# First two weight chunks in pieces between the samples' loads, and layer 3's bands turned after the first layer 2

## Chip, cores and metric

The kernel runs on one core of one Trainium2 chip. Its time is the device time of one execution in microseconds (us). The time before is the median of three executions. A profiled execution of the same kernel gives the trace that is read below; its times are counted from the start of its span. TensorE is PE in the rows, VectorE DVE, ScalarE ACT, GpSimd POOL and SyncE, which here only issues DMA transfers, SP.

## What is computed

Input `x` is 8 samples of 64 channels of 128 x 128, fp32. Four layers follow, each adding a function of the group-normalised `x` (32 groups of 2 channels) to `x`:

```
x = x + L0(gn(x))   # 3x3 convolutions and a dynamic 3x3 filter
x = x + L1(gn(x), weights1, refine_weights1)
x = x + L2(gn(x))   # depthwise 3x3, stencils summed with alpha
x = x + L3(gn(x))   # depthwise 9x9, one kernel K for all channels

# L1, with dht_2d a discrete Hartley transform, w of shape (64, 64, 32, 32)
x_ht = dht_2d(x)
out_ht = pad(einsum('bixy,ioxy->boxy', x_ht[:, :, :32, :32], w1))
x_refine = x * (abs(x - idht_2d(out_ht)) > 0.1)
out_ht = out_ht + pad(einsum('bixy,ioxy->boxy', dht_2d(x_refine)[:, :, :32, :32], w2))
return idht_2d(out_ht)
```

The two places of this document are the first `einsum` (the first mixing, its weights are `weights1`, 16 MB) and the start of layers 2 and 3.

## The kernel before

The program is a row of stages, each ending with a barrier of all engines: layer 0, `layer1_analyse`, `layer1_refine`, `layers2_and_3`. Inside a stage every engine has its own list of instructions, written out by hand and executed in order; semaphores (`wait_ge`, `then_inc`) tie them together. All large transfers stand on SP's queue.

**`layer1_analyse`** (L838 on) goes through the samples one after another. `X` holds two samples (`a_x`). SP loads a sample in 8 transfers of 512 KB (`load`, L910) as soon as PE has read the sample two before it (`rows_done`) and DVE has taken its statistics (`bn_done`). Samples 2 to 7 are loaded in a loop of three passes with two samples each; PE, DVE and ACT have loops of the same form. Per sample PE makes the transform of the rows (`forward_rows`, L732), with ACT copying out of PSUM (`a_t`), and of the columns of the sample before (`forward_columns`, L741). DVE makes the group statistics (L1024), PE sums them (L986), DVE and ACT work out scale and shift in a chain of small steps, and PE turns them into columns (`turn`, L975), after which DVE goes on with the next sample.

Then comes the mixing (class `Mixing`): 1024 modes in four chunks of 128. For every mode PE multiplies a 64 x 64 matrix of weights with the 8 samples (`multiply`, L811), 128 matrices of two halves in a chunk; the trace has 256 matmul records for a chunk, each with a weight load. DVE spreads the samples' values for a chunk (`spread`, L793, `a_hd`) and copies the results out of four PSUM banks (`take`, L826). `Mixing.load` (L769) brings a chunk of weights in two transfers of 2 MB, one per 64 partitions, in runs of 512 bytes. Chunk 0 and 1 have buffers of their own (`a_w`), chunk 2 takes the place of sample 6 in `X` (so it waits until that sample's rows are done), chunk 3 that of `a_t` (so it waits until the last columns are done). On SP all four stand behind the last sample's load. The same class serves the second mixing in `layer1_refine`, where the refining weights are loaded.

**`layers2_and_3`** runs layer 2 of sample b beside layer 3 of sample b - 1. For sample 0 there is no layer 3 beside it. Layer 2 of a sample: the inverse transform of layer 1 is added to `x`, then come statistics, chain (L653 to L670 on DVE, with one square root on ACT, `std`, L1640), normalising (ACT L1647 and L1654, POOL L1714), convolution (PE L1782), addition and statistics on DVE (L1879, L1867), and a second chain with a second square root for layer 3. Layer 3 multiplies with band matrices `B3` on PE (L1792). They are loaded by SP in 72 small transfers (`load_quad_bands`, L1422) into `B3R`, a place in `OW` (`s_ow`), and ACT reorders ("turns") them into `B3` (`s_b`, L1690). `B2H` and `B2L` are the bands of layer 2. In ACT's list the turning stands before the first square root, and PE waits for both of ACT's steps (`b_hi`) before its first convolution of layer 2.

Of the kernel before, what the change touches and what calls it, by code (L numbers as in the profile page):

```python
# [5 lines left out]
B, C, H, W = 8, 64, 128, 128  # L6
# [739 lines left out]
class Mixing:  # L746
# [4 lines left out]
    QM = 128  # L751
    CHUNKS = MODES // QM
    EIGHT = 8
    GROUPS = QM // F
    TURNS = F // EIGHT

# [6 lines left out]
        self.out_done = sem(f"{name}_out_done")  # L763
        self.stored = [sem(f"{name}_stored{q}") for q in range(self.CHUNKS)]

    def load(self, sp, weights, q):
        for half in range(2):
            x = F // 2 * half + 4 * q
            sp.dma_start(self.wt[q][C * half:C * half + C, :, :],  # L769
                         weights[:, :, x:x + 4, :].rearrange("i o x y -> i o (x y)")).then_inc(self.w_in[q], 16)  # L770

    def rows(self, dram, q):
        for j in range(self.GROUPS):
# [24 lines left out]

    def multiply(self, pe, q):
        s = q % 2  # L800
        pe.wait_ge(self.w_in[q], 32)
        pe.wait_ge(self.hd_done, q + 1)
        for n in range(self.TURNS):
            at = self.TURNS * q + n
            if at >= len(self.banks):
                pe.wait_ge(self.out_done, at - len(self.banks) + 1)
            bank = self.banks[at % len(self.banks)]
            for v in range(self.EIGHT):
                for j in range(self.GROUPS):
                    m = F * j + self.EIGHT * n + v  # L810
                    last = pe.matmul(bank[F * j:F * j + 2 * B, C * v:C * v + C], self.hd[:, s, m, :],  # L811
                                     self.wt[q][:, :, m], start=True, stop=True)
            last.then_inc(self.pe_done, 1)
# [16 lines left out]
def layer1_analyse(nc, t):  # L830
# [7 lines left out]
    with ExitStack() as ctx:  # L838
# [67 lines left out]
        @block.sync  # L906
        def _(sp):
            def load(b, s):
                for c in range(0, C, 8):
                    sp.dma_start(X[:, s, c:c + 8, :], x1[b, :, c:c + 8, :]).then_inc(x_in[s][c // 32], 16)  # L910

            load(0, 0)
            load(1, 1)
            with sp.Fori(1, B // 2) as bb:
                for s in range(2):

                    sp.wait_ge(rows_done, NT * (2 * bb + (s - 1)))
                    sp.wait_ge(bn_done, 2 * bb + (s - 1))
                    load(2 * bb + s, s)
            mix.load(sp, t.weights1, 0)  # L920
            mix.load(sp, t.weights1, 1)
            sp.wait_ge(rows_done, NT * (B - 1))
            sp.wait_ge(bn_done, B - 1)
            mix.load(sp, t.weights1, 2)
            sp.wait_ge(cols_done, B)
            mix.load(sp, t.weights1, 3)
            for q in range(mix.CHUNKS):
                mix.store(sp, t.o_ht, q)
            for q in range(mix.CHUNKS):
                sp.wait_ge(mix.stored[q], 16 * mix.GROUPS)  # L930
# [503 lines left out]
def layers2_and_3(nc, t):  # L1434
# [20 lines left out]
    with ExitStack() as ctx:  # L1455
# [181 lines left out]
        def _(act):  # L1637
# [34 lines left out]
            def body(b, s, here, before):  # L1672
                for q in range(NI):
                    if here:
                        act.wait_ge(icols_done, NI * b + (q + 1))
                        act.activation(ZH[:, q % RING_Z, :], pZ[q % 2][:, :], ACT.Copy).then_inc(zh_out, 1)
                    if before:
                        by_phase(b - 1, 1 - s, 1 + q // 4, range(2 * (q % 4), 2 * (q % 4) + 2))
                    if b > 1:
                        if q == 0:  # L1680
                            replace(act, b - 2, 1)
                        if q == 3:
                            store(act, b - 2, 2)
                        if q == 6:
                            store(act, b - 2, 3)
                if not before:
                    act.wait_ge(built, BUILT)
                    act.activation(B2H[:, :, :], B2[:, :, :], ACT.Copy).then_inc(b_hi, 1)
                    act.wait_ge(bands_in, BANDS)
                    act.activation(B3[:, :, :, :].rearrange("p a k m -> p (a k) m").rearrange("p k (o f) -> p k o f", f=PHASES),  # L1690
                                   B3R.rearrange("p a k m -> p (a k) m").rearrange("p k (f o) -> p k o f", f=PHASES),
                                   ACT.Copy).then_inc(b_hi, 1)
                if before:
                    by_phase(b - 1, 1 - s, 3, ALL)
                if here:
                    std(2, b)
                    act.wait_ge(scale_done[2], b + 1)
                    for q in range(NT):
                        normalised(b, s, q)
                    if before:  # L1700
                        store(act, b - 1, 1)
                        replace(act, b - 1, 0)
                    std(3, b)
                    by_phase(b, s, 0, ALL)

# [60 lines left out]
        def _(pe):  # L1766
# [43 lines left out]
                inverse_row_halves(pe, pR, ZH[:, n % RING_Z, :], ZL[:, n % RING_Z, :], inv_parts).then_inc(irows_done, 1)  # L1810

            def body(b, s, here, before):
                for n in range(NI):
                    if here:
                        rows(b, n)
# [10 lines left out]
                if here:  # L1826
                    if not before:
                        pe.wait_ge(b_lo, 1)
                        pe.wait_ge(b_hi, 2)
                    convolve2(b)  # L1830
                if before:
                    convolve3(b - 1, range(MID, MID + 2))
# [292 lines left out]
```

## Time and profile before

| | us |
|---|---|
| median of 3 executions | 3522.3 (3518.74 to 3523.03) |
| profiled execution | 3525.79 |
| its span | 3524.0 |
| PE busy | 3093.8 (88%) |
| DVE busy | 2690.0 (76%) |
| POOL busy | 2342.5 (66%) |
| ACT busy | 1639.6 (47%) |

"Busy" counts an engine's own instructions; a row of the trace names the line, the engine, the operation and what it writes and reads, with the busy time, and in brackets the idle time of the engine just before and what ended it ("issue": nothing that the profile shows). By the timeline `layer1_analyse` goes from 1937 to 2171, its mixing on PE from 2105.70 to 2163.86, `layer1_refine` from there to 2566, and `layers2_and_3` from there to the end.

### The profile page before, as it was taken

The page shows a single profiled execution, that of the slowest core. Times are in us where ns is not written, and L with a number is a line of the kernel's source. Part 1 is how long each engine was busy: PE and PEld are TensorE (multiplying, and loading weights), DVE is VectorE, ACT ScalarE, POOL GpSimd, SP SyncE. Part 2 cuts the span into 40 slices and gives each one's busy share as a digit, 9 for nine tenths or more (in the row PEclk, how much of TensorE's full clock was granted, in tenths as well). Part 3 has the DMA queues.
Part 4 walks back from the last instruction along what each step waited for, and adds up shares of the span by engine and source line. Part 5 has one row for each costly group of instructions (what it writes and reads, how often), then busy time and mean ns, then how long its engine had stood idle before and what let it go on. Part 6 is the DMA issues. An engine that isn't in the chain of part 4 may idle for free. (4 is left out here: it accounts for less than half of the span.)

```text
span 3524.0 us, 65875 instructions
## 1 busy us (share of the span) xinstructions
PE 3093.8 (88%) x24560; PEld 1946.3 (55%) x24560; DVE 2690.0 (76%) x4431; ACT 1639.6 (47%) x2872; POOL 2342.5 (66%) x1288
## 2 busy tenths in 40 slices
PE   3899999999999999999997765788628999999997
PEld 2455565555555655555554664666525555556552
DVE  1899989999999999999996773878446667665661
ACT  6445455454454554544431221778015544544551
POOL 1789989899899998998996000545024556655554
PEclk9999999999999999999999887999769999999998
DMA  6456455564554655544443799635833667767657
GB/s 144 96 133 149 117 147 128 125 154 123 130 147 119 154 130 134 141 113 113 121 116 81 280 218 221 165 112 142 147 101 100 153 163 184 178 165 184 170 134 192
DMA packets 626796, 513.03 MB, mean 146 GB/s; under 512 B 110848, under 2 KB 522304, under 8 KB 625728
## 3 DMA queue, kind: packets, MB, share of 16 engines
q1 hardware_dynamic: 578352, 472.47, 54.7%
q10 hardware_dynamic: 48144, 36.57, 3.5%
q8 instruction: 187, 3.06, 0.4%
q14 instruction: 113, 0.93, 0.1%
HBM read 258.27 MB, written 71.30 MB: 94 GB/s over the span
## 5 line engine op out<-in xcount | busy, mean ns | idle before, releaser
L272 POOL TENSOR_TENSOR c_pr<-c_pr 128x1024 f32<-128x1024 f32 x384 | 946.1, 2464 | 92.2 <-DVE c_pr L589 64.5
L489 PE MATMUL c_p<-c_y,w_hi 64*64 64x512 f32 x1024 | 528.4, 617 | 58.8 <-DVE c_pr L589 29.6
L589 DVE SCALAR_TENSOR_TENSOR c_pr<-c_p,b3p,c_x0o 128x512 f32<-128x512 f32 x640 | 474.3, 742 | 85.7 <-PE c_p L492 42.0
L492 PE MATMUL c_p<-c_ys,w_hi 64*64 64x512 f32 x1024 | 528.8, 618 | 0.0
L491 PE MATMUL c_p<-c_ys,w_hi 64*64 64x512 f32 x1024 | 528.8, 618 | 0.0
L490 PE MATMUL c_p<-c_y,w_hi 64*64 64x512 f32 x1024 | 528.7, 618 | 0.0
L598 DVE SCALAR_TENSOR_TENSOR c_py<-c_x0o,c_w,c_py 128x512 f32<-128x512 f32 x640 | 475.6, 743 | 13.7 <-ACT c_py L402 12.9
L1792 PE MATMUL s_pc<-s_gw,s_b 128*128 128x512 f32 x960 | 435.7, 605 | 12.4 <-DMA s_gw<-s_g 10.1
L1290 POOL TENSOR_TENSOR r_out<-r_x,r_out 128x1024 f32<-128x1024 f32 x64 | 154.1, 2407 | 412.5 <-DVE r_out L1359 412.4
L464 PE MATMUL c_pf<-c_th,wf_hi 128*128 128x512 f32 x768 | 356.8, 465 | 6.5 <-DVE c_out L609 5.6
L464 PE MATMUL c_p<-c_xh,w_hi 128*128 128x512 f32 x768 | 335.8, 437 | 10.5 <-POOL c_xl L298 8.8
L1733 POOL TENSOR_TENSOR s_x<-s_x,s_ob 128x512 f32<-128x512 f32 x128 | 196.1, 1561 | 207.6 <-DMA s_ob<-s_ow 207.6
L464 PE MATMUL c_p<-c_xl,w_hi 128*128 128x512 f32 x768 | 308.5, 402 | 0.0
L1792 PEld LDWEIGHTS s_pc<-s_gw,s_b 128*128 128x128 f32 x960 | 178.6, 191 | 232.8 <-issue 216.8
L464 PE MATMUL c_p<-c_xh,w_lo 128*128 128x512 f32 x768 | 307.0, 400 | 0.0
L464 PE MATMUL c_pf<-c_th,wf_lo 128*128 128x512 f32 x768 | 306.7, 399 | 0.0
L464 PE MATMUL c_pf<-c_tl,wf_hi 128*128 128x512 f32 x768 | 306.1, 399 | 0.0
L589 DVE SCALAR_TENSOR_TENSOR c_pr<-c_p,b3p,c_x0e 128x512 f32<-128x512 f32 x384 | 284.9, 742 | 27.0 <-PE c_p L492 27.0
L394 ACT ACTIVATE c_th<-c_to 128x650 fp32r<-128x650 f32 x128 | 95.6, 747 | 435.4 <-PE c_pf L464 413.7
L489 PEld LDWEIGHTS c_p<-c_y,w_hi 64*64 64x64 f32 x1024 | 105.9, 132 | 332.9 <-DVE c_pr L589 150.0
L598 DVE SCALAR_TENSOR_TENSOR c_py<-c_x0e,c_w,c_py 128x512 f32<-128x512 f32 x384 | 285.6, 744 | 0.2
L298 POOL TENSOR_TENSOR c_xl<-c_x,c_xh 128x650 fp32r<-128x650 f32 x128 | 220.6, 1724 | 93.5 <-ACT c_xh L418 93.3
(225 smaller groups left out, 7172.5 us busy)
## 6 DMA issues: line engine op xcount, KB each, us to landing
s_gw<-s_g SPq DMA_DIRECT2D x160, 272.0 KB, 5.4
c_x<-in_x_rows_dram SPq DMA_DIRECT2D x256, 160.0 KB, 3.4
c_x0o<-c_x0e SPq DMA_DIRECT2D x256, 130.0 KB, 3.6
c_xc<-in_x_dram SPq DMA_DIRECT2D x128, 256.0 KB, 4.5
c_ys<-c_y SPq DMA_DIRECT2D x256, 128.0 KB, 3.0
c_to<-c_te SPq DMA_DIRECT2D x256, 128.0 KB, 2.5
c_xr<-in_x_dram SPq DMA_DIRECT2D x256, 128.0 KB, 2.8
x<-c_out SPq DMA_DIRECT2D x256, 128.0 KB, 2.4
```

Source lines behind the costliest of these rows:

```text
L272: pool.tensor_tensor(PR[:, 2 * k:2 * k + 2, :], PR[:, 2 * k - 2:2 * k, :], PR[:, 2 * k:2 * k + 2, :], ALU.add).then_inc(add_done, 1)
L298: pool.tensor_tensor(XL[:, x.s, :, :], XT[:, x.s, :, :], XH[:, x.s, :, :], ALU.subtract).then_inc(xl_done, 1)
L464: ins = pe.matmul(psum[:, :], w[:, tap, :], x[:, s, d:d + SL, dx:dx + W], start=(n == 0), stop=(n == 17))
L489: pe.matmul(a[LO, :], w3[LO, k, LO], Y[LO, m.s, :], **both)
L490: pe.matmul(b[UP, :], w3[UP, k + 1, UP], Y[UP, m.s, :], **both)
L491: pe.matmul(a[UP, :], w3[LO, k, LO], YS[LO, m.s, :], **both)
L492: pe.matmul(b[LO, :], w3[UP, k + 1, UP], YS[UP, m.s, :], **both).then_inc(w3_done, 2)
L589: dve.scalar_tensor_tensor(rows(PR[:, k, :] if k < 8 else PL[:, m.s, :]), rows(p3[(9 * m.n + k) % 4][:, :]), t.b3p[:, bass.ds(m.b, 1), k], ...
L598: dve.scalar_tensor_tensor(y, shifted(d, k), w1[:, k:k + 1], y, ALU.mult, ALU.add)\
L1290: pool.tensor_tensor(d, pairs(s1, n), d, ALU.subtract).then_inc(diff_done, 1)
L1733: ins = pool.tensor_tensor(x, x, OB[:, g % 2, :, c:c + CT, :].rearrange("p f c j -> p c j f"), ALU.add)
L1792: ins = pe.matmul(pC[u % 3][:, :], B3[:, kind, quad, :], GW[:, strip_of(u)[1], :, quad:quad + QUADS], start=(quad == 0), stop=(quad == 2))
```

## The change

Two edits. First, `Mixing.load` brings a chunk in 8 pieces of 512 KB (16 output channels for 64 partitions each), and the semaphore target becomes 128. In `layer1_analyse` SP's loop is written out, and two pieces stand behind each sample's load: the 16 pieces of chunk 0 and 1 come behind samples 1 to 7, with four behind the last. Chunk 2 and 3, and all chunks of the second mixing, keep their places and are loaded in 8 pieces each. Second, ACT turns layer 3's bands behind the last normalising of sample 0's layer 2, before the second square root. PE waits for it at the head of sample 1 instead of before layer 2's first convolution.

```diff
     def load(self, sp, weights, q, pieces=range(PIECES)):
-        for half in range(2):
+        for piece in pieces:
+            half, n = divmod(piece, self.PIECES // 2)
             x = F // 2 * half + 4 * q
-            sp.dma_start(self.wt[q][C * half:C * half + C, :, :],
-                         weights[:, :, x:x + 4, :]...
+            o = slice(16 * n, 16 * n + 16)
+            sp.dma_start(self.wt[q][C * half:C * half + C, o, :],
+                         weights[:, o, x:x + 4, :]...
...
-        pe.wait_ge(self.w_in[q], 32)
+        pe.wait_ge(self.w_in[q], 16 * self.PIECES)
...
+            def pieces(n):
+                q, piece = divmod(n, mix.PIECES)
+                mix.load(sp, t.weights1, q, range(piece, piece + 2))
             load(0, 0)
             load(1, 1)
-            with sp.Fori(1, B // 2) as bb:
-                for s in range(2):
-                    sp.wait_ge(rows_done, NT * (2 * bb + (s - 1)))
-                    sp.wait_ge(bn_done, 2 * bb + (s - 1))
-                    load(2 * bb + s, s)
-            mix.load(sp, t.weights1, 0)
-            mix.load(sp, t.weights1, 1)
+            pieces(0)
+            for b in range(2, B):
+                sp.wait_ge(rows_done, NT * (b - 1))
+                sp.wait_ge(bn_done, b - 1)
+                load(b, b % 2)
+                pieces(2 * b - 2)
+            pieces(14)
...
@@ ScalarE, body of a sample
-                    act.wait_ge(bands_in, BANDS)
-                    act.activation(B3..., B3R..., ACT.Copy).then_inc(b_hi, 1)
...
+                    if not before:
+                        act.wait_ge(bands_in, BANDS)
+                        act.activation(B3..., B3R..., ACT.Copy).then_inc(b_hi, 1)
                     std(3, b)
...
@@ TensorE, body of a sample
+                if b == 1:
+                    pe.wait_ge(b_hi, 2)
...
-                        pe.wait_ge(b_hi, 2)
+                        pe.wait_ge(b_hi, 1)
```

SP's queue in `layer1_analyse`, from the first sample's load to the stores of the result, before (`a_x` is a sample or chunk 2, `a_w` chunk 0 and 1, `a_t` chunk 3; the rows between belong to the loop):

```order
L910 DMA a_x<-x 128x1024 x16
L914 UNCONDITIONAL_BRANCH
...
L914 COMPARE_AND_BRANCH
L769 DMA a_w<-in_weights_dram 64x64x128 x4
L769 DMA a_x<-in_weights_dram 64x64x128 x2
L769 DMA a_t<-in_weights_dram 64x64x128 x2
L784 DMA o_ht<-a_x 16x2048 x16
```

The same stretch with the change:

```order
L913 DMA a_x<-x 128x1024 x16
L772 DMA a_w<-in_weights_dram 64x16x128 x2
L913 DMA a_x<-x 128x1024 x8
L772 DMA a_w<-in_weights_dram 64x16x128 x2
...
L913 DMA a_x<-x 128x1024 x8
L772 DMA a_w<-in_weights_dram 64x16x128 x4
L772 DMA a_x<-in_weights_dram 64x16x128 x8
L772 DMA a_t<-in_weights_dram 64x16x128 x8
L787 DMA o_ht<-a_x 16x2048 x16
```

Chunk 0 and 1 moved from behind the last sample to between the samples, and every chunk has a quarter of the former size per transfer.

ACT at sample 0 of the last stage, before, with what each instruction waits for (L1688 and L1690 are the bands, L1640 a square root, L1647 and L1654 normalising, L1664 layer 3's input):

```order
L1676 ACTIVATE s_zh<-s_pz 128x512 [waits s_icols_done] x8
L1688 ACTIVATE s_b2h<-s_ob 128x384 [waits s_built]
L1690 ACTIVATE s_b<-s_ow 128x768 [waits s_bands_in]
L1640 ACTIVATE s_gs_std<-s_gs_var 128x32 [waits s_chain2]
L1647 ACTIVATE s_g<-s_x,s_sc 128x2x128 [waits s_scale_done2]
...
L1654 ACTIVATE s_g2h<-s_g 128x520 [waits s_conv2_done,s_g2_done]
L1640 ACTIVATE s_gs_std<-s_gs_var 128x32 [waits s_chain3]
L1664 ACTIVATE s_g<-s_x,s_sc 128x2x32x4 [waits s_scale_done3]
```

And with the change:

```order
L1682 ACTIVATE s_zh<-s_pz 128x512 [waits s_icols_done] x8
L1694 ACTIVATE s_b2h<-s_ob 128x384 [waits s_built]
L1646 ACTIVATE s_gs_std<-s_gs_var 128x32 [waits s_chain2]
L1653 ACTIVATE s_g<-s_x,s_sc 128x2x128 [waits s_scale_done2]
...
L1660 ACTIVATE s_g2h<-s_g 128x520 [waits s_conv2_done,s_g2_done]
L1707 ACTIVATE s_b<-s_ow 128x768 [waits s_bands_in]
L1646 ACTIVATE s_gs_std<-s_gs_var 128x32 [waits s_chain3]
L1670 ACTIVATE s_g<-s_x,s_sc 128x2x32x4 [waits s_scale_done3]
```

The turning, with its wait for the 72 transfers, moved from ahead of the first square root to ahead of the second.

## Rows read from the trace of the kernel before

**Rows 1.** The page, part 1: busy us (share), instructions.

```profile
PE 3093.8 (88%) x24560; PEld 1946.3 (55%) x24560; DVE 2690.0 (76%) x4431; ACT 1639.6 (47%) x2872; POOL 2342.5 (66%) x1288
```

**Rows 2.** List of waits, 2520 to 2760: total us, times, longest.

```profile
ACT s_b L1690 <- DMA s_ow<-in_band_dram: 36.9, 1, 36.9
PE s_pa L1782 <- POOL s_g2l L1714: 32.8, 1, 32.8
...
DVE s_gs_r L665 <- ACT s_gs_std L1640: 27.5, 3, 26.7
```

**Rows 3.** Timeline, first chain of the last stage: start, busy us.

```profile
2612.40 0.18 DVE L663 TENSOR_SCALAR s_gs_var<-s_gs_var 128x32 f32<-128x32 f32 x1
...
2639.01 0.21 ACT L1640 ACTIVATE s_gs_std<-s_gs_var 128x32 f32<-128x32 f32 x1
```

**Rows 4.** Timeline, end of sample 0's layer 2 and start of sample 1.

```profile
2685.66 0.23 ACT L1640 ACTIVATE s_gs_std<-s_gs_var 128x32 f32<-128x32 f32 x1 [12.49 <-DVE s_gs_var L663]
...
2693.07 0.69 DVE L1853 TENSOR_TENSOR s_zl<-s_pz,s_zh 128x512 fp32r<-128x512 f32 x1 [5.51 <-ACT s_zh L1676]
```

**Rows 5.** Timeline of SP's queue, bands, then x of samples 1 and 2.

```profile
2589.70 46.46 SPq L1422 DMA_DIRECT2D s_ow<-in_band_dram  x72
2636.20 6.12 SPq L1560 DMA_DIRECT2D s_x<-x  x12
```

**Rows 6.** Timeline of SP's queue, weights of the first mixing.

```profile
2061.40 34.85 SPq L769 DMA_DIRECT2D a_w<-in_weights_dram  x4
2096.35 20.25 SPq L769 DMA_DIRECT2D a_x<-in_weights_dram  x2
2116.64 21.81 SPq L769 DMA_DIRECT2D a_t<-in_weights_dram  x2
```

**Rows 7.** Timeline of PE, first mixing.

```profile
2105.70 6.21 PE L811 MATMUL a_pt<-a_w,a_hd 128*16 128x64 f32 x164 [4.76 <-DVE a_hd L793]
2115.66 4.59 PE L811 MATMUL a_pt<-a_w,a_hd 128*16 128x64 f32 x128 [3.75 <-issue]
2123.79 4.59 PE L811 MATMUL a_pt<-a_w,a_hd 128*16 128x64 f32 x128 [3.55 <-issue]
...
2151.20 3.35 PE L811 MATMUL a_pt<-a_x,a_hd 128*16 128x64 f32 x89 [4.81 <-issue]
...
2154.49 9.37 PE L811 MATMUL a_pt<-a_t,a_hd 128*16 128x64 f32 x253
```

**Rows 8.** List of waits, 2100 to 2172.

```profile
PE a_pt L811 <- issue: 20.8, 5, 4.9
```

**Rows 9.** DMA view, 2068 to 2140: rate in 40 slices; packets, MB, share.

```profile
GB/s 282 203 196 205 201 201 220 200 205 205 198 214 210 200 205 205 198 219 202 211 196 199 203 216 211 196 205 198 214 215 195 205 205 198 216 205 203 205 200 206
...
q8 instruction: 5, 0.08, 0.6%
```

**Rows 10.** Timeline of PE, turns from one sample to the next.

```profile
1970.76 1.56 PE L732 MATMUL a_pt<-a_rows,a_x 128*64 128x64 f32 x46 [1.18 <-issue]
...
2032.80 0.80 PE L986 MATMUL a_ps<-a_gs_sums,a_ones 128*128 128x128 f32 x2 [5.15 <-DVE a_gs_sums L655]
...
2052.49 0.80 PE L986 MATMUL a_ps<-a_gs_sums,a_ones 128*128 128x128 f32 x2 [4.74 <-DVE a_gs_sums L655]
...
2072.19 3.68 PE L732 MATMUL a_pt<-a_rows,a_x 128*64 128x64 f32 x64
```

**Rows 11.** DMA view, 2030 to 2095 (first two lines) and 1964 to 2022.

```profile
GB/s 3 0 0 0 0 179 416 396 401 413 424 333 20 0 0 0 3 244 416 408 406 416 418 367 213 197 200 204 200 201 221 200 205 205 202 199 219 207 200 205
...
q1 hardware_dynamic: 13049, 13.88, 82.7%
...
q8 instruction: 9, 0.15, 1.0%
```

**Rows 12.** Timeline of DVE, first mixing: a copy and two spreads.

```profile
2119.18 0.69 DVE L826 COPY a_x<-a_pt 128x512 f32<-128x512 f32 x1 [1.51 <-PE a_pt L811]
2119.91 3.82 DVE L793 TENSOR_TENSOR a_hd<-a_h,a_factor 64x1024 f32<-64x1024 f32 x2
```

More of the change, by code:

```diff
@@ L753 @@
     EIGHT = 8
+    PIECES = 8
     GROUPS = QM // F
@@ L764, in __init__, with load @@
         self.stored = [sem(f"{name}_stored{q}") for q in range(self.CHUNKS)]
-    def load(self, sp, weights, q):
-        for half in range(2):
+    def load(self, sp, weights, q, pieces=range(PIECES)):
+        for piece in pieces:
+            half, n = divmod(piece, self.PIECES // 2)
             x = F // 2 * half + 4 * q
-            sp.dma_start(self.wt[q][C * half:C * half + C, :, :],
-                         weights[:, :, x:x + 4, :].rearrange("i o x y -> i o (x y)")).then_inc(self.w_in[q], 16)
+            o = slice(16 * n, 16 * n + 16)
+            sp.dma_start(self.wt[q][C * half:C * half + C, o, :],
+                         weights[:, o, x:x + 4, :].rearrange("i o x y -> i o (x y)")).then_inc(self.w_in[q], 16)
     def rows(self, dram, q):
@@ L1688, in body @@
                     act.activation(B2H[:, :, :], B2[:, :, :], ACT.Copy).then_inc(b_hi, 1)
-                    act.wait_ge(bands_in, BANDS)
-                    act.activation(B3[:, :, :, :].rearrange("p a k m -> p (a k) m").rearrange("p k (o f) -> p k o f", f=PHASES),
-                                   B3R.rearrange("p a k m -> p (a k) m").rearrange("p k (f o) -> p k o f", f=PHASES),
-                                   ACT.Copy).then_inc(b_hi, 1)
                 if before:
@@ L1702, in body @@
                         replace(act, b - 1, 0)
+                    if not before:
+                        act.wait_ge(bands_in, BANDS)
+                        act.activation(B3[:, :, :, :].rearrange("p a k m -> p (a k) m").rearrange("p k (o f) -> p k o f", f=PHASES),
+                                       B3R.rearrange("p a k m -> p (a k) m").rearrange("p k (f o) -> p k o f", f=PHASES),
+                                       ACT.Copy).then_inc(b_hi, 1)
                     std(3, b)
```

## Prediction

> **What bounds the kernel now.** I read the page first: TensorE (PE) is busy for 88% of the span [rows 1]. Two places remain where it stands still for a long time, and each of them has one half of the change. So I read the list of waits there, then the timelines, then the DMA view.
>
> The first place is the start of the last stage. ScalarE (ACT) waits 36.9 us for the bands of layer 3, VectorE (DVE) waits 26.7 us for the one square root that stands behind this on ACT's queue, and PE waits 32.8 us for the first tile of layer 2 [rows 2]. The wait that ends last is the bands': SP issues 72 small transfers from 2589.70 to 2636.16 [rows 5]. No work of layer 2 needs them; they hold it up only because ACT takes its instructions in order.
>
> The second place is the first mixing of layer 1, PE's four chunks of 256 matmul records from 2105.70 on. The weights arrive as one stream: SP issues chunk 0 and 1 at 2061.40, is held by a full queue for 34.85 us, then issues chunk 2 and 3 until 2138.45 [rows 6]. But PE does not wait for them in name. It stops five times, each time after 128 records and not at a chunk's edge, for 20.8 us in all, with "issue" as the reason [rows 7, 8]. 128 matmuls and 128 weight loads are 256 instructions, and the instruction queue moves five packets, 0.08 MB or 16 KB each, in 72 us in which the weights keep the DMA engines at some 205 GB/s [rows 9]. From 2154.49 on, when the weights have landed, 253 records run in one piece [rows 7]. I conclude that PE waits for its own code, whose fetch stands behind weight descriptors. The Trainium skill ("Runtime: NRT & Kernel Launch", Instruction fetch mechanics) says that code comes in blocks of 16 KiB, the next one fetched while the current one executes, and that crossing a block costs little since it is mostly hidden. The block size agrees with the trace; that it is hidden agrees only with the stretch after 2154.49.
>
> **Part 1, the bands turned later.** DVE's variance is ready at 2612.40 + 0.18 = 2612.58. ACT's square root runs at 2639.01 [rows 3]; without the bands ahead of it, it runs at about 2612.61, since later in the same sample it follows the same DVE instruction by 0.03 us [rows 4]. That is 2639.01 - 2612.61 = 26.4 us, and everything behind it moves by this: scales, normalising, convolution of layer 2. Is something else late next?
> - The turning itself (the 1.5 us between the end of the 36.9 us wait and the square root [rows 2, 3]) now stands before the second square root. ACT is idle there for 12.49 us [rows 4], so it is hidden. The bands land by 2637.6; ACT gets there at about 2673 - 26 = 2647, some 9 us later. PE's new wait at the head of sample 1 comes after that.
> - SP's queue is not changed here: it issues x of sample 1 and half of sample 2 from 2636.20 for 6.12 us [rows 5], 6 MB that at some 400 GB/s land by about 2652. Sample 1 starts on DVE at 2693.07 [rows 4], then at 2667. Slack 15 us.
> So -26.4 us. Bounds: nothing lets it be more; code fetched beside the x loads, which now fall into the convolution instead of ahead of it, costs 1.18 us in the one row that I have [rows 10], and there are two or three such fetches: -23 to -26.4.
>
> **Part 2, gain in the mixing.** 16 MB of weights at 205 GB/s are 20.4 us a chunk. Now they start at about 2069, where the rate falls from that of x to theirs [rows 9], and end 82 us later, at about 2151. With the change chunk 0 and 1 go beside the samples, except for four pieces (2 MB, 10 us: 2069 to 2079). Chunk 2 waits for sample 6's rows, which end at 2072.19 + 3.68 = 2075.9 [rows 10], so it streams 2079 to 2099.5. Chunk 3 waits for the last columns (2101, before PE's 4.76 us of idle time ahead of 2105.70 [rows 7]) and streams from about 2103 to 2123.5. DVE's spreading sets PE's start at 2105.70 and stays. Of the five stops the first two (ends 2115.66 and 2123.79) still lie in this stream, the last three don't: 20.8 - 3.75 - 3.55 = 13.5 us. Cross-check: after 2123.79 there are 1024 - 164 - 128 = 732 records; at 36.4 ns each (the last 348 records from 2151.20 to 2163.86) they end at 2150.4 instead of 2163.9. The weights are there in time: chunk 3 lands at 2124 and is asked for at about 2141. DVE's spread and four copies, 3.8 + 4 x 0.69 = 6.6 us a chunk [rows 12], fit beside 9.3 us of PE. Stores and the stage's end follow PE by the same 7.5 us as now. Bounds: 0, if the stops have another cause, to -20.8, if all five go.
>
> **Part 3, cost beside the samples.** Per sample of 19.7 us (2052.49 - 2032.80 [rows 10]) the DMA engines now move 4.2 MB at some 400 GB/s, 10.3 us, and then stand still [rows 11]; two pieces add 1 MB, 5.1 us. 15.4 us fit. A sample's load is issued some 20 us before PE's first row of it and lands after about 10, and the pieces are queued behind it, so x is not later by more than the rest of a preceding pair, 2 us at the first sample. SP's loop becomes straight code; its issues stay ahead.
> What the pieces can touch is PE's code. The turn from one sample to the next is a chain through PE: the matmul of the sums at 2052.49, which PE awaited for 4.74 us [rows 10], then the rest of the sample's rows and the small matmuls that turn the scales, on which DVE waits before it goes on. The pieces arrive just then, about 11 us after a load was issued. From the fourth sample on it costs nothing: between 2030 and 2095 the view lists the data queue alone and no packet of an instruction queue [rows 11], PE runs its loop out of what it holds. In the first three turns it fetches: nine blocks from 1964 to 2022 [rows 11]. Beside an x load such a fetch cost 1.18 us [rows 10]; beside weights it costs 3.55 to 4.91 us [rows 7]. One slow fetch a turn is 3 x 4.2 = 12.6 us if nothing hides it and 0 if the 4.7 us of idle time before the sums do. I take 3 x 1.18 = 3.5 us, nearer to the lower end, as half of PE's work in a turn lies ahead of that idle time. Bounds 0 to +14.
>
> **Part 4, the second mixing.** It uses the same loader, so 8 pieces a chunk in place of 2. Bytes, order and bandwidth are the same, and SP is held by the full queue there anyway (34.85 us for four large issues [rows 6]), so more issues add nothing: 0, bounds -3 and +3, one stop's worth.
>
> **The sum.** -26.4 - 13.5 + 3.5 + 0 = -36.4 us. The profiled execution took 3525.8 us, 3.5 above the median of 3522.3. 3525.8 - 36.4 = 3489.4; against the median **3485.9, so 3486**.
>
> **Rivals.**
> - A, the stops stay: "issue" does not name a releaser, and the same five stops could come from PE's own fetching, whatever the DMA does. For it: they are evenly spaced. Against it: 253 records without a stop once the weights are in. Then 3522.3 - 26.4 + 3.5 = 3499. The same time comes out if the pieces' slow fetches (14 us) eat the gain. Beside it stands the skill's rule named above: crossings are mostly hidden, so shifting DMA traffic would bring nothing. The last 253 records speak for the rule, the five stops against it. Chance 0.20.
> - B, all five stops go, since the third chunk's end leaves a gap and PE gets ahead on code: 3522.3 - 26.4 - 20.8 + 3.5 = 3479. Against it: chunk 3 streams through both first stops. Chance 0.12.
> - C, half of part 1 only: layer 2 starts at once but meets a second wait, the x loads of sample 1 or code, which I price at half of 26.4: 3522.3 - 13.2 - 13.5 + 3.5 = 3499. The slack of 15 us speaks against it. Chance 0.08.
> - D, slower than before: the pieces make every x load late. After the load there are 19.7 - 10.3 = 9.4 us of DMA time a sample; each us that a pair takes beyond this delays all six following samples by 1 us. It takes 36.4 / 6 = 6 us more, a pair of 15.5 us or 68 GB/s, to lose what the rest gives. The decision point is 9.4 us for a pair; weights now move at 205 GB/s, 5.1 us. Chance 0.03.
> - That the change doesn't do what it says: that chunk 0 and 1 come early but nobody waited for them. That is so, and is A's and my ground: the gain is not in their arrival but in the quiet they leave.
>
> **How the numbers follow.** My case has 0.57, with its own range of 3477 to 3497 (-26.4 to -23, -13.5, 0 to +14, +-3, in their middle parts). B lies within it, A and C just above. For 8 in 10 the range is 3475 to 3501. A measurement of this kernel can tell about 0.2%, 7 us, from no change. All cases but D are faster by more than that, even A by 23 us: faster 0.95, same 0.02, slower 0.03.
>
> **What the profile after would show.** Part 1: ACT's first square root of the last stage within 0.3 us of DVE's variance, the turned bands between the last normalising and the second square root, and no long wait behind them. Part 2: the DMA share falls to nothing some 18 to 20 us after PE's mixing starts; two "issue" stops instead of five, mixing over in about 45 us instead of 58. Part 3: turns 1 to 3 longer than 19.7 us by about 1 us each, "issue" before a_pt or a_ph; turns 4 to 7 unchanged. I am wrong if five stops remain with idle DMA engines, if DVE waits on an x load after the first, or if layer 2 of sample 0 meets another wait of over 3 us.

## The result, and the profile after

| | before | after |
|---|---|---|
| median, us | 3522.66 (3518.74 to 3530.34, 4 executions) | 3480.62 (3478.08 to 3483.9, 4 executions) |
| profiled execution, us | 3525.79 | 3482.48 |
| its span, us | 3524.0 | 3480.7 |
| mean granted clock | 0.955 | 0.958 |

The ratio is 0.9881, with a 95% interval of 0.9869 to 0.9894. The change takes 42 us off the kernel; 36.4 were forecast. The spans of the two profiled executions differ by 43.3 us. The page's first row after the change, which answers to [rows 1], shows the same work in less time:

```profile
PE 3095.8 (89%) x24560; PEld 1948.2 (56%) x24560; DVE 2698.2 (78%) x4431; ACT 1639.5 (47%) x2872; POOL 2340.2 (67%) x1288
```

Counts are unchanged and busy times nearly so: what went is idle time. To see where, I cut the span at SP's first issue of each stage (times in us; "layer 0" is everything ahead of `layer1_analyse`):

| stage | before | after | difference |
|---|---|---|---|
| layer 0 | 1937.4 | 1940.3 | +2.9 |
| `layer1_analyse` | 234.0 | 229.3 | -4.7 |
| `layer1_refine` | 394.9 | 388.5 | -6.3 |
| `layers2_and_3` | 957.8 | 922.6 | -35.2 |

Such a table of one execution each carries noise: stages with the same code differed by up to 8 us between the executions of this document (layer 0 took 1937.4 to 1945.1 us, the last stage with the bands in their old place 949.7 to 957.8, of which this one is the longest). Means over several kernels stand further down.

**Start of the last stage.** The list of waits of after, 2510 to 2720 us, has these two rows where [rows 2] had 32.8 and 27.5 us; ACT's wait of 36.9 us for the bands is not in it.

```profile
PE s_pa L1789 <- POOL s_g2l L1721: 6.4, 1, 6.4
...
DVE s_gs_r L665 <- ACT s_gs_std L1646: 1.1, 3, 0.4
```

DVE and ACT in the same place, to be held against [rows 3, 4] (start, busy time, instruction, idle time before it and what ended it):

```profile
2603.76 0.18 DVE L663 TENSOR_SCALAR s_gs_var<-s_gs_var 128x32 f32<-128x32 f32 x1
```

```profile
2603.98 0.23 ACT L1646 ACTIVATE s_gs_std<-s_gs_var 128x32 f32<-128x32 f32 x1 [12.07 <-DVE s_gs_var L663]
...
2636.53 0.64 ACT L1660 ACTIVATE s_g2h<-s_g 128x520 fp32r<-128x520 f32 x1 [0.51 <-PE s_pa L1789]
2637.07 1.63 ACT L1707 ACTIVATE s_b<-s_ow 128x768 f32<-128x768 f32 x1
2649.40 0.23 ACT L1646 ACTIVATE s_gs_std<-s_gs_var 128x32 f32<-128x32 f32 x1 [10.69 <-DVE s_gs_var L663]
```

The variance ends at 2603.94 and the root runs at 2603.98; before, it ran 26.4 us behind. The turning of the bands (L1707) starts behind the last row of the first sample's layer 2 with no idle time in its brackets, and ACT then still stands idle for 10.69 us until the next root. SP's queue shows that the bands were there in time: their last issue ends at 2629.38, 7.7 us before they are turned.

```profile
2581.42 47.96 SPq L1428 DMA_DIRECT2D s_ow<-in_band_dram  x72
2629.43 6.04 SPq L1566 DMA_DIRECT2D s_x<-x  x12
```

**First mixing.** PE's timeline, which answers to [rows 7]:

```profile
2119.69 6.21 PE L814 MATMUL a_pt<-a_w,a_hd 128*16 128x64 f32 x164 [4.77 <-DVE a_hd L796]
2128.57 4.58 PE L814 MATMUL a_pt<-a_w,a_hd 128*16 128x64 f32 x128 [2.67 <-issue]
2136.43 7.91 PE L814 MATMUL a_pt<-a_w,a_hd 128*16 128x64 f32 x217 [3.28 <-issue]
...
2144.18 8.89 PE L814 MATMUL a_pt<-a_x,a_hd 128*16 128x64 f32 x249
...
2153.01 9.08 PE L814 MATMUL a_pt<-a_t,a_hd 128*16 128x64 f32 x253
```

Two stops are left of five, and they stand where two were said to stay, after 164 and after 128 more records. From 2136.43 on the rest runs in one piece. The mixing takes 2162.09 - 2119.69 = 42.4 us instead of 58.2. The DMA view from 2085 to 2150 (40 slices of 1.625 us) shows the weights end at about 2139, 19 us after the mixing starts; in [rows 9] they fill the whole view:

```profile
GB/s 199 195 192 201 205 219 208 207 210 208 209 219 211 210 210 206 193 19 0 181 211 195 198 199 200 211 208 201 190 206 200 240 245 48 0 10 0 86 96 161
```

The gap in the middle is the one between chunk 2 and chunk 3. In SP's queue the last issue of chunk 3 ends at 2131.26, and the long row of four issues in [rows 6] is gone: the four pieces left over take 11.53 us.

```profile
2074.53 11.53 SPq L772 DMA_DIRECT2D a_w<-in_weights_dram  x4
2089.93 16.49 SPq L772 DMA_DIRECT2D a_x<-in_weights_dram  x8
2114.96 16.30 SPq L772 DMA_DIRECT2D a_t<-in_weights_dram  x8
```

**The turns before it.** The matmuls of the sums (`a_ps`) mark the turns from one sample to the next. From PE's timeline of after, with stops between them:

```profile
1960.82 0.80 PE L992 MATMUL a_ps<-a_gs_sums,a_ones 128*128 128x128 f32 x2 [3.50 <-DVE a_gs_sums L655]
...
1976.34 1.69 PE L732 MATMUL a_pt<-a_rows,a_x 128*64 128x64 f32 x46 [2.79 <-issue]
...
1979.72 0.80 PE L992 MATMUL a_ps<-a_gs_sums,a_ones 128*128 128x128 f32 x2
...
1990.90 1.42 PE L741 MATMUL a_ph<-a_cols,a_t 128*64 128x32 f32 x28 [3.20 <-issue]
...
2000.40 0.49 PE L992 MATMUL a_ps<-a_gs_sums,a_ones 128*128 128x128 f32 x2
...
2006.85 2.09 PE L732 MATMUL a_pt<-a_rows,a_x 128*64 128x64 f32 x33 [4.89 <-issue]
...
2024.79 0.49 PE L992 MATMUL a_ps<-a_gs_sums,a_ones 128*128 128x128 f32 x2 [2.88 <-DVE a_gs_sums L655]
...
2028.71 2.93 PE L732 MATMUL a_pt<-a_rows,a_x 128*64 128x64 f32 x49 [2.53 <-issue]
...
2046.96 0.80 PE L992 MATMUL a_ps<-a_gs_sums,a_ones 128*128 128x128 f32 x2 [5.14 <-DVE a_gs_sums L655]
```

| turn | 1 | 2 | 3 | 4 | 5 | 6 | 7 | sum |
|---|---|---|---|---|---|---|---|---|
| before | 18.0 | 18.7 | 18.4 | 19.8 | 19.7 | 19.0 | 19.2 | 132.8 |
| after | 18.9 | 20.7 | 24.4 | 22.2 | 19.6 | 18.9 | 19.2 | 143.8 |

Turns 1 to 4 are longer by 11.2 us together, turn 3 by 5.9 alone, and turns 5 to 7 are as they were. So the stage gives 11 of the 15.8 us that its mixing won back to the turns. The rows leave out three shorter stops with "issue" beside the samples (1.14 to 1.62 us); the kernel before had three in all, of 1.18, 1.66 and 1.28 us.

**Second mixing.** Three stops of 12.2 us became four of 7.0. The list of waits, 2500 to 2560 us, of before and then of after:

```profile
PE r_pr L811 <- issue: 12.2, 3, 4.7
```

```profile
PE r_pr L814 <- issue: 7.0, 4, 2.8
```

From its first to its last matmul it takes 45.4 us instead of 50.4. This was forecast at no change.

### The profile page after: what moved, and what is told of

The parts are those of the page before. It is cut to its first block and busy times, and to the rows that moved or that the text cites. A ratio compares the mean times of both kernels' runs of the same rounds, so it can differ in the third digit from the quotient of the medians.

```text
span 3480.7 us, 65814 instructions
## 1 busy us (share of the span) xinstructions
PE 3095.8 (89%) x24560; PEld 1948.2 (56%) x24560; DVE 2698.2 (78%) x4431; ACT 1639.5 (47%) x2872; POOL 2340.2 (67%) x1288
## 5 line engine op out<-in xcount | busy, mean ns | idle before, releaser
L464 PEld LDWEIGHTS c_p<-c_xh,w_hi 128*128 128x128 f32 x768 | 147.6, 192 | 241.9 <-issue 216.4
```

The costliest lines, as they stand in the source:

```text
L464: ins = pe.matmul(psum[:, :], w[:, tap, :], x[:, s, d:d + SL, dx:dx + W], start=(n == 0), stop=(n == 17))
```

## Experiments

The main theory: the bands' late place cost 26.4 us; PE stops in the mixing because its code is fetched beside a stream of weights, and the early chunks remove stops by ending this stream sooner. The rivals: PE's stops are its own (then only the bands count); it is the early arrival of the weights that counts; the size of the transfers matters, not their place. In all tables below the stages are cut as above, and each is from one profiled execution. The ratios of runs compare each kernel with the kernel before as it ran beside it.

### One part alone

**Bands alone.** The kernel before, with this edit only:

```diff
-                    act.wait_ge(bands_in, BANDS)
-                    act.activation(B3[...], B3R[...], ACT.Copy).then_inc(b_hi, 1)
...
+                    if not before:
+                        act.wait_ge(bands_in, BANDS)
+                        act.activation(B3[...], B3R[...], ACT.Copy).then_inc(b_hi, 1)
                     std(3, b)
...
+                if b == 1:
+                    pe.wait_ge(b_hi, 2)
...
-                        pe.wait_ge(b_hi, 2)
+                        pe.wait_ge(b_hi, 1)
```

> The kernel before with the bands turned later, and nothing else. Mine: the second chain's square root of the last stage comes 27 to 28 us earlier and all of it reaches the end: 3522.7 - 28 = 3494.7 (3492 to 3497); what the profile after shows beyond that in the last stage (35.2 us shorter in all, 7 of them in samples 1 to 7 and the tail) is the spread between two executions. Rival: the whole 35 us belong to this edit, because the earlier start changes how later samples meet their transfers: 3488.

Measured: 3499.6 us beside 3523.8, ratio 0.9928 (0.9914 to 0.9942). The list of waits, 2520 to 2760, has after's rows to the tenth:

```profile
PE s_pa L1783 <- POOL s_g2l L1715: 6.4, 1, 6.4
...
DVE s_gs_r L665 <- ACT s_gs_std L1640: 1.1, 3, 0.4
```

0.72% of 3523.8 is 25.4 us, 20 to 30 by the interval; the 28 us expected lie in it, though the median is above the range of 3492 to 3497 that was named. Part 1 stands alone, and it is whole: the rival that priced it at half is out, and so is the one that gave it all 35 us. Its first mixing takes 57.9 us, as before.

**The weights alone.** The changed kernel with the bands turned in their old place (the edit above, undone).

> The kernel with the change but the bands turned where they were. Mine: layer1_analyse some 5 us shorter (15 us less in the mixing, 11 more in the turns of samples 1 to 4) and layer1_refine some 5 us shorter from the smaller transfers: 3522.7 - 10 = 3513 (3509 to 3517). Rival, the refining stage is spread and not the edit: 3518.

Measured: 3507.89 us, ratio 0.9946 (0.9928 to 0.9965), 19 us less, 12 to 25 by the interval. PE's timeline in the first mixing again has two stops:

```profile
2128.26 4.60 PE L814 MATMUL a_pt<-a_w,a_hd 128*16 128x64 f32 x128 [3.35 <-issue]
2136.12 7.74 PE L814 MATMUL a_pt<-a_w,a_hd 128*16 128x64 f32 x217 [3.26 <-issue]
```

It takes 43.0 us. The two halves add up: 0.72% + 0.54% = 1.26%, beside 1.19% for both at once. But the 19 us are not all accounted for. The stages that the edit touches explain some 12 us (below), 10 were expected, and the six executions lie as far apart as 3494.57 and 3514.02 us.

**Small pieces alone.** The kernel before with the new `load` (eight transfers of 512 KB for a chunk instead of two of 2 MB), but every chunk loaded where it was.

```diff
-        for half in range(2):
+        for piece in pieces:
+            half, n = divmod(piece, self.PIECES // 2)
...
-        pe.wait_ge(self.w_in[q], 32)
+        pe.wait_ge(self.w_in[q], 16 * self.PIECES)
```

> The kernel before with every chunk of weights loaded in 8 transfers of 512 KB at its old place in SP's queue. If the size of a transfer sets how long PE waits for its code beside it, the stops become shorter, from 3.5 to 4.9 us each to some 2 to 3, in both mixings: 3522.7 - 10 = 3513, with a first mixing of 50 us or less and a second of 46. Rival, only when the weights come matters: both mixings as before, 3522.7 within 3.

Measured: 3518.93 us, ratio 0.9986 (0.9972 to 1.0): hardly a change. But inside the stage much is different. PE's timeline of the first mixing:

```profile
2108.54 15.51 PE L814 MATMUL a_pt<-a_w,a_hd 128*16 128x64 f32 x420 [4.76 <-DVE a_hd L796]
2124.42 3.46 PE L814 MATMUL a_pt<-a_w,a_hd 128*16 128x64 f32 x92 [0.36 <-issue]
2139.21 9.85 PE L814 MATMUL a_pt<-a_x,a_hd 128*16 128x64 f32 x256 [11.33 <-DMA a_x<-in_weights_dram]
2160.51 9.51 PE L814 MATMUL a_pt<-a_t,a_hd 128*16 128x64 f32 x256 [11.44 <-DMA a_t<-in_weights_dram]
```

and the DMA view, 2060 to 2170 (slices of 2.75 us):

```profile
GB/s 165 405 408 423 284 200 202 202 210 200 198 201 209 199 199 203 203 195 189 197 204 191 190 201 197 185 183 199 195 195 194 202 195 176 172 173 213 149 140 6
```

The stops in the first two chunks are almost gone, although the weights still stream beside them: 420 records in one piece, then 0.36 us. And nothing is won: PE now reaches chunk 2 sooner than its weights and waits 11.33 us for them, and then 11.44 us for chunk 3. The expected 50 us or less for this mixing missed; it takes 61.5. Two things follow. The stops depend on how the weights are cut into transfers. And the end of the weight stream is a second bound right behind the stops: in the kernel before they hid it. There the last weights landed at 2153.2 and PE's first matmul of chunk 3 came at 2154.27, 1 us later. Without an earlier start of the stream no shorter stop is worth anything here. The stream itself was a little slower in this run: from its first issue to its last landing it took 96.1 us (2064.4 to 2160.5) instead of 91.8 (2061.4 to 2153.2), and from 2107 to 2150 the slices above are at 183 to 204 GB/s, where [rows 9] has 195 to 220. The second mixing, where nobody waits for weights, does gain: 46.9 us instead of 50.4, with stops of 2.66, 3.09 and 3.02 us.

### What the stops are

**Half of the weights.** The kernel before; chunks 2 and 3 of the first mixing are not loaded but computed with the weights of chunks 0 and 1, so the stream ends before most of the mixing.

```diff
+        mix.wt = [mix.wt[0], mix.wt[1], mix.wt[0], mix.wt[1]]
+        mix.w_in = [mix.w_in[0], mix.w_in[1], mix.w_in[0], mix.w_in[1]]
...
-            mix.load(sp, t.weights1, 2)
...
-            mix.load(sp, t.weights1, 3)
```

> The kernel before with chunk 2 and 3 of the first mixing computed with the weights of chunk 0 and 1, which are not loaded a second time: 8 MB less to move. Mine: the stream ends at about 2110, so of the stops with no named releaser at most one or two remain, and nobody waits for weights: a mixing of 39 to 44 us instead of 58.2. Rival, PE's own fetching makes the stops whatever the DMA engines do: five stops of 3.5 to 4.9 us and 58 us.

Measured, one execution: 3494.93 us. PE's timeline:

```profile
2106.36 6.23 PE L811 MATMUL a_pt<-a_w,a_hd 128*16 128x64 f32 x164 [4.77 <-DVE a_hd L793]
2112.90 29.99 PE L811 MATMUL a_pt<-a_w,a_hd 128*16 128x64 f32 x860 [0.31 <-issue]
```

and the DMA view, 2065 to 2130 (slices of 1.625 us):

```profile
GB/s 424 421 389 158 200 205 205 204 205 213 211 204 204 205 204 212 213 204 206 204 204 207 219 204 206 203 201 195 42 0 10 0 86 86 141 30 0 10 101 182
...
q8 instruction: 6, 0.10, 0.7%
```

The stream ends at about 2111. From then on 860 records run without a stop; the slices of 10 GB/s in an otherwise quiet view are the fetches, and they cost PE nothing. Of the five stops of [rows 7] one of 0.31 us is left, and the mixing takes 36.5 us. The rival that PE's stops are its own is out.

That the engine waits for code, and not for something else that the stream holds up, can be read from the packets of the instruction queue. In the kernel before, the five that belong to the stops start at 2112.74, 2121.12, 2129.51, 2138.71 and 2148.26, 16 KB each, and last 1.34 to 1.38 us; PE goes on at 2115.66, 2123.79, 2132.20, 2141.70 and 2151.20, each time 1.3 to 1.7 us after such a packet has ended. It is the same for all 69 stops with "issue" in the two mixings of the eleven kernels of this document: each ends 1.2 to 1.9 us after the end of an instruction packet. In the first mixing a packet itself is no slower beside 2 MB transfers (1.34 to 1.46 us) than beside 512 KB (1.34 to 1.46 us). What differs is when it starts: in the kernel before 0.8 to 1.9 us after PE has stopped, in the small pieces alone, at the one stop left, 2.5 us ahead of it.

**Early chunks, the rest in large transfers.** The changed kernel, but chunks 2 and 3 and the whole second mixing in two transfers of 2 MB each.

```diff
+        if pieces is None:
+            for half in range(2):
+                x = F // 2 * half + 4 * q
+                sp.dma_start(self.wt[q][C * half:C * half + C, :, :],
+                             weights[:, :, x:x + 4, :].rearrange("i o x y -> i o (x y)")).then_inc(self.w_in[q], 16)
+            return
...
-        pe.wait_ge(self.w_in[q], 16 * self.PIECES)
+        pe.wait_ge(self.w_in[q], 16 * self.PIECES if self.early and q < 2 else 32)
```

> The kernel with the change, but chunk 2 and 3 of the first mixing and all chunks of the second are loaded in two transfers of 2 MB again; the 16 early pieces stay. If smaller transfers shorten PE's stops, the first mixing has stops of 3.5 to 4.9 us again and takes 45 us or more instead of 42.4, the second takes 50 to 51 us instead of 45.4, and the refining stage is 395 to 397 us long instead of 388.5: 3480.6 + 9 = 3489. Rival, the spread between executions made the refining stage shorter: 3481.

Measured: 3484.79 us beside 3522.56, ratio 0.9886 (0.9864 to 0.9909). PE's timeline of the first mixing, and under it a row of the list of waits, 2500 to 2560:

```profile
2119.54 4.57 PE L821 MATMUL a_pt<-a_w,a_hd 128*16 128x64 f32 x128 [3.22 <-issue]
2129.05 7.76 PE L821 MATMUL a_pt<-a_w,a_hd 128*16 128x64 f32 x218 [4.94 <-issue]
```

```profile
PE r_pr L821 <- issue: 12.2, 3, 5.0
```

This is the change as the prediction costed it, with 2 MB transfers wherever they were: two stops of 3 to 5 us, a mixing of 44.4 us, and a second mixing of 50.3 us with its 12.2 us of stops back. In the changed kernel the two stops are 8.16 - 5.95 = 2.2 us shorter, and the second mixing's 5.2 us. The first of these is small: the same code in the weights alone has stops of 6.61 us, 1.55 shorter. The whole kernel's time doesn't tell this one from the changed kernel (0.9886 and 0.9881), and the 3489 expected was too high; the second mixing does.

**Pieces of 256 KB.** The changed kernel with `PIECES = 16`, `o = slice(8 * n, 8 * n + 8)`, four pieces at each place in place of two.

> The kernel with the change, with pieces of 256 KB, twice as many at the same places. If a fetch of code waits for about what the queued transfers hold, the turns of samples 1 to 4 (86 us in all against 75 before) come down to some 80 and the stops in the mixings to under 2 us: 3480.6 - 8 = 3473. Rival, only the share of weight traffic counts, or smaller transfers are slower themselves: 3481 or up to 5 more.

Measured: 3478.15 us, ratio 0.9864 (0.9839 to 0.989). The first mixing has three short stops and takes 42.4 us, the same as with 512 KB; the second takes 46.2 us with stops of 1.1, 2.0, 2.75 and 1.98 us.

```profile
2122.70 4.59 PE L814 MATMUL a_pt<-a_w,a_hd 128*16 128x64 f32 x128 [2.39 <-issue]
2129.18 4.62 PE L814 MATMUL a_pt<-a_w,a_hd 128*16 128x64 f32 x128 [1.89 <-issue]
2135.39 3.36 PE L814 MATMUL a_pt<-a_w,a_hd 128*16 128x64 f32 x90 [1.60 <-issue]
```

So halving the transfers once more doesn't shorten the mixings in this place. Nor does it shorten the turns: turns 1 to 4 take 81.4 us, and with 512 KB pieces they took 86.1, 79.8 and 79.7 in three kernels. The idea that a fetch waits for what the queued transfers hold is not borne out by this run. Yet `layer1_refine` takes 382.3 us, 6.3 less than after, for a reason that I did not find.

### Where to put the early pieces

**Behind the last three samples.** The changed kernel, but no pieces beside samples 1 to 4; four each behind the loads of samples 5 and 6, the rest behind sample 7.

```diff
-            pieces(0)
...
-                pieces(2 * b - 2)
-            pieces(14)
+                if b >= B - 3:
+                    pieces(4 * (b - (B - 3)))
+                    pieces(4 * (b - (B - 3)) + 2)
+            for n in range(12, 16, 2):
+                pieces(n)
```

> The kernel with the change, but the 16 early pieces stand behind the loads of samples 5, 6 and 7 (4, 4 and 8), where PE runs its loop out of what it holds. If the 11 us that samples 1 to 4 became longer are PE's code fetched beside the pieces, the sums follow each other as before (18 to 19.8 us) and these 11 us come back, less at most one more stop in the mixing (3 us), whose stream ends later: 3480.6 - 9 = 3472 (3469 to 3475). Rival, the pieces delay the samples' loads or SP, wherever they stand: the turns that have pieces become longer by 2 to 6 us each and the time stays at 3480.

Measured: 3474.52 us, ratio 0.9852 (0.9836 to 0.9868). PE's timeline, the turns and then the last chunk:

```profile
1982.37 0.49 PE L994 MATMUL a_ps<-a_gs_sums,a_ones 128*128 128x128 f32 x2 [2.57 <-DVE a_gs_sums L655]
...
2001.06 0.80 PE L994 MATMUL a_ps<-a_gs_sums,a_ones 128*128 128x128 f32 x2 [3.06 <-DVE a_gs_sums L655]
...
2019.49 0.49 PE L994 MATMUL a_ps<-a_gs_sums,a_ones 128*128 128x128 f32 x2 [1.36 <-DVE a_gs_sums L655]
...
2037.15 0.80 PE L994 MATMUL a_ps<-a_gs_sums,a_ones 128*128 128x128 f32 x2 [5.13 <-DVE a_gs_sums L655]
...
2145.76 9.49 PE L814 MATMUL a_pt<-a_t,a_hd 128*16 128x64 f32 x256 [4.26 <-DMA a_t<-in_weights_dram]
```

Turns 2 and 3 are 18.7 and 18.4 us again, as in the kernel before, and the seven together 130.2 us instead of 143.8. The stage takes 219.4 us, 9.9 less than after and 4.6 less than the weights alone, whose code for this stage is after's. PE now waits 4.26 us for the weights of chunk 3: the stream has become the bound.

**The same with 256 KB pieces, and a fourth sample.** One kernel with the last kernel's places and sixteen pieces a chunk (8, 8 and 16); one with 2, 4, 4 and 6 pieces of 512 KB behind samples 4 to 7.

> The late pieces (behind the loads of samples 5, 6 and 7) in transfers of 256 KB. If both effects are what they seem, they add only in the second mixing, since the turns are free of the pieces already: the turns as in the kernel before (128 to 131 us for seven), the first mixing again ended by the landing of chunk 3, about 46 us: 3474.5 - 2 = 3472. Rival, finer pieces cost SP and the DMA engines more: 3477 or more.

> The late pieces of 512 KB with two of them behind the load of sample 4 and two fewer behind that of sample 7. The stream of the mixing ends 5 us earlier, so PE's wait of 4.3 us for chunk 3 goes, and the turn into sample 4 or 5 becomes up to 2.5 us longer: 3474.5 - 2 = 3472, with a mixing of 42 to 43 us. Rival, the mixing gets stops of 2.5 to 3.5 us in its place, as in the kernel with the change, and nothing is won: 3475 or more.

Measured: 3473.07 us (ratio 0.9876, 0.986 to 0.9893) and 3473.68 us (0.9876, 0.9859 to 0.9892), both beside 3517.47. The fourth sample does what it should: the wait for chunk 3 falls from 4.26 to 2.44 us.

```profile
2134.11 9.52 PE L814 MATMUL a_pt<-a_t,a_hd 128*16 128x64 f32 x256 [2.44 <-DMA a_t<-in_weights_dram]
```

The stage takes 215.1 and 212.8 us. All three kernels with late pieces are faster than the kernel before beyond doubt. Over the changed kernel their gain is less sure. The medians of 3473 to 3474.5 us cannot be set against its 3480.6 directly, as the kernel before ran at 3517.47 us beside the last two and at 3522.66 beside the changed one. By ratio these two are worth 1.24%, the changed kernel 1.19% and the one with pieces behind the last three samples 1.48%; the 2 us that each of the two was to win over that one don't show. Its interval alone ends below after's, by 0.0001; the other two overlap with it. The stage is 10 to 16.5 us shorter than after's, and 5 to 11 shorter than in the weights alone. How much of this reaches the end stays open. With 256 KB pieces the second mixing took 40.1 us here and 46.2 in the kernel with early pieces, though its loader is the same in both; the runs don't show why.

### The runs side by side

| | `layer1_analyse` | turns | first mixing | `layer1_refine` | second mixing | last stage |
|---|---|---|---|---|---|---|
| before | 234.0 | 132.8 | 58.2 | 394.9 | 50.4 | 957.8 |
| after | 229.3 | 143.8 | 42.4 | 388.5 | 45.4 | 922.6 |
| bands alone | 229.6 | 129.1 | 57.9 | 397.0 | 51.1 | 928.2 |
| weights alone | 224.0 | 137.9 | 43.0 | 388.5 | 44.8 | 953.0 |
| small pieces alone | 232.8 | 128.2 | 61.5 | 390.6 | 46.9 | 952.2 |
| late pieces | 219.4 | 130.2 | 45.9 | 388.8 | 46.4 | 924.4 |
| early, rest large | 224.5 | 137.3 | 44.4 | 393.3 | 50.3 | 925.3 |
| half of the weights | 209.7 | 129.3 | 36.5 | 393.0 | 50.4 | 949.7 |
| 256 KB, early | 224.8 | 139.2 | 42.4 | 382.3 | 46.2 | 928.2 |
| 256 KB, late | 215.1 | 129.6 | 43.1 | 380.0 | 40.1 | 928.9 |
| late, four samples | 212.8 | 128.2 | 41.9 | 387.6 | 45.9 | 924.4 |

Read by column, with means: the last stage is 953.2 us in the four kernels with the bands' old place and 926.0 in the seven with the new one, -27.2. The turns are 129.6 us in the seven kernels with no piece beside samples 1 to 3, and 139.6 in the four with them, +9.9. `layer1_refine` is 394.5 us with 2 MB transfers (four kernels, 393.0 to 397.0) and 388.8 with 512 KB (five, 387.6 to 390.6), -5.7; the second mixing inside it has means of 50.6 and 45.9, -4.7. The first mixing is 58.2 and 42.4 (57.9 and 43.0 in the other two kernels with the same code there). The sum is -27.2 - 15.8 + 9.9 - 5.7 = -38.8 us; the 3 us that are left to the 42 measured are within what these stages differ by between executions.

## Why the prediction was right, point by point

**What bounded the kernel: right, with one thing unseen.** The two places were the right ones, and both were held by what was named. Half of the weights shows what the prediction had only argued, that the stops belong to the stream. What it had not seen was the bound behind them. It reckoned that the weights would be there in time in the changed kernel, and they were. It also said that "nobody waited" for the early arrival of chunks 0 and 1. In name that is so, but the small pieces alone show that shorter stops are turned at once into 22.8 us of waiting for weights. The gain is thus not "in the quiet they leave" alone; it needs the earlier end of the stream as well, and the change happens to give both. It was luck that one edit served the reason that I had and the one that I had not.

**Part 1: right in mechanism and size.** -26.4 forecast, -25.4 for the bands alone by its ratio, -27.2 by the stages. The turned bands lie in an idle time of ACT, as said, and nothing stood ready to be late next.

**Part 2: right in mechanism, a little too small.** Two stops stayed and three went, and the mixing was to take about 45 us; it took 42.4. With large transfers behind the early chunks it takes 44.4, so the forecast was sound for the transfers that it was reckoned with. The 2 us between these two go with the size of chunk 2's and 3's pieces; 0.6 us of them lie within what two executions of the same code differ by (42.4 and 43.0).

**Part 3: mis-sized, 3.5 taken and about 10 measured.** The stops beside the samples came as described, but the term was three fetches at 1.18 us. The rows show 2.79, 3.20, 4.89 and 2.53 us, in four turns instead of three, and three shorter stops stand between them. The 1.18 us was also not a price to add: such stops stand in the kernel before already, 4.1 us in three, and all seven of after come to 17.5 us, 13.4 more. The choice of the low end rested on idle time ahead of the sums that would hide half of them. At the second and third of the sums above that idle time is gone: they have none in their brackets. Two of the stops (2006.85 and 2028.71) come behind the sums, where nothing hides them. The bound of +14 held. The late pieces are the test: without traffic of weights there, the turns are back at their old length.

**Part 4: the step that failed.** "Bytes, order and bandwidth are the same ... so more issues add nothing: 0." Bytes and order were the same, and SP was no bottleneck; but how the weights were cut into transfers changed how long PE waited for its code. Measured, -5.7 us in `layer1_refine`, beyond the bound of -3, and the kernel with the large transfers in this place takes it back. The prediction had the means to ask: it had named transfers as what code stands behind, and then costed a change of their size as if only bytes mattered.

**The sum.** The errors ran against each other: +6.4 in part 3, and -0.8, -2.3 and -5.7 in parts 1, 2 and 4. They come to -2.4, from -36.4 to the -38.8 above. The median of 3480.6 lies in the range, 5.4 us below the forecast; these 2.4 us and the 3 us that the stages leave open make up the difference. That the total is so close owes something to errors of opposite sign. Rival B, which stands at 3479 and so nearer in time, is out by its mechanism: two stops stayed. So is rival A, as the stops went with the stream.

## What to carry to other kernels

When a bulk transfer runs beside unrolled code, look for matmuls that stop after the same number of records with no releaser, and for a packet of the instruction queue just ahead of each new start: here that was the code's fetch, behind the bulk. It helps to end the bulk sooner, to keep it away from the stretches where an engine runs its code for the first time, and perhaps to cut it into smaller transfers, which shortened the stops here from 2 MB to 512 KB but not from there to 256 KB in the same places; but look first for what is next, as a stop can hide a wait for the very data that the transfer brings. And an instruction that waits for a late load belongs behind the work that doesn't need it, in an idle time of the same engine.

## What the runs showed of the hardware

**At nearly one rate, a fetch's price in the mixings went with the size of the transfers beside it.** At some 185 to 205 GB/s of weights PE's stops every 128 records were 2.4 to 5.0 us beside 2 MB transfers, none to 3.4 us beside 512 KB, and 0.6 to 2.8 us beside 256 KB; with the stream over they were 0.44 us at most, and mostly none. Beside the samples, where x loads and 512 KB pieces run together, they were 1.1 to 4.9 us, so the size is not all of it. The Trainium skill ("Runtime: NRT & Kernel Launch", Instruction fetch mechanics) says that crossing from one block of code to the next costs little, since the next one is fetched meanwhile. The run with half of the weights agrees (860 records, no stop); [rows 7, 8] differ with 20.8 us in five crossings, and here the measurement decides. Why size matters is open. In the first mixing a transfer of 2 MB landed 25.7 us after its issue (median of the kernel before), one of 512 KB 10.2 us (small pieces alone), one of 256 KB 8.1 us (early places). At 205 GB/s this is an estimated 5.3, 2.1 and 1.7 MB queued up to its end, so smaller transfers also meant less in the queue, and no run changes one without the other. Open too is why the 512 KB pieces left stops of 2.67 and 3.28 us in the changed kernel and 0.36 in the small pieces alone.

**Small transfers lost little of the rate.** In 2 MB transfers the weights of the first mixing moved at 205 to 206 GB/s (means of three stretches of 18 to 28 us in the kernel before), in 512 KB pieces at 201 to 206 after the change and at 202, 195 and 192 in the small pieces alone, where the whole stream took 5% longer. x in 512 KB transfers moved at some 400 [rows 11]. The Trainium skill ("DMA: Bandwidth & Descriptors", Bandwidth) advises 1 MiB or more in a transfer, for at least 75% of the peak, below a table of transfers issued from GpSimd. Here, with many transfers in SP's queue, pieces of half that size lost at most 7%, and in 256 KB pieces the mixings were as short as in 512 KB.
